# Transfers of keys, queries and contexts with 64 rows as their outermost count

**Profile.** One profiled execution on the slowest core, in us unless ns is written; L12 is line 12 of the kernel. 1 busy time (PEld: TensorE's weight loads), 2 busy tenths in 40 slices (PEclk: granted clock), 3 DMA queues, 4 the chain that ended last, 5 costly groups with the idle time before them and its releaser, 6 DMA issues.

```text
span 1403.1 us, 16363 instructions
## 1 busy us (share of the span) xinstructions
PE 1039.5 (74%) x5842; PEld 476.9 (34%) x5842; DVE 702.2 (50%) x1267; ACT 851.6 (61%) x1083; POOL 347.4 (25%) x318
## 2 busy tenths in 40 slices
PE   1677357659865778678769877478687689999998
PEld 0111012323223223322234233123242256666566
DVE  3111063315435374176347751768347488889620
ACT  0576347447854677567639876378578565765452
POOL 1000000101232231233223321333214134654500
PEclk7797779869977978789869999699789799999999
DMA  4251122212412132223221231224121232123220
GB/s 115 70 147 63 55 70 66 65 46 71 122 58 60 63 83 76 71 82 100 73 71 48 87 104 51 76 71 125 61 69 58 59 87 83 62 98 113 68 60 16
DMA packets 136380, 106.06 MB, mean 76 GB/s; under 512 B 88241, under 2 KB 103377, under 8 KB 136273
## 3 DMA queue, kind: packets, MB, share of 16 engines
q1 hardware_dynamic: 136128, 104.63, 24.3%
q10 hardware_dynamic: 144, 0.00, 0.0%
HBM read 75.25 MB, written 29.36 MB: 75 GB/s over the span
## 4 chain that ended last, share of the span: by engine, by line
PE 27%; DMA 22%; SPq 19%; DVE 12%; issue 10%; ACT 6%; POOL 3%; DVEq 0%; ACTq 0%; POOLq 0%
DMA R<-VD 14%; SPq L758 8%; PE PS L1463 5%; PE PS L1495 5%; ACT R L916 4%; PE PS L1622 4%; PE PS L1440 4%; DMA OD<-R 3%; PE PS L1610 3%; SPq L700 3%; DVE R L1263 2%; SPq L682 2%; DVE R L1254 2%; SPq L748 2%; PE PS L1566 1%
## 5 line engine op out<-in xcount | busy, mean ns | idle before, releaser
L916 ACT ACTIVATE R<-PS 128x1024 f32<-128x1024 f32 x512 | 488.3, 1034 | 230.5 <-PE PS L1440 227.0
L1463 PE MATMUL PS<-R 128*32 128x512 f32 x2048 | 316.0, 666 | 4.8 <-DVE R L1207 4.6
L1440 PE MATMUL PS<-RA 32*128 32x512 f32 x1024 | 194.1, 541 | 128.5 <-DMA RA<-QD 57.7
L1495 PE MATMUL PS<-RB,WR 128*128 128x512 f32 x640 | 199.0, 452 | 90.3 <-DVE RB L1219 28.2
L869 POOL TENSOR_TENSOR R<-R 128x512 f32<-128x512 f32 x128 | 186.6, 1463 | 290.6 <-ACT R L991 150.6
L1254 DVE TENSOR_TENSOR R<-R 128x512 f32<-128x512 f32 x128 | 105.0, 820 | 245.4 <-DMA R<-VD 241.0
L1440 PEld LDWEIGHTS PS<-RA 32*128 32x128 f32 x1024 | 75.5, 198 | 370.4 <-ACT R L916 172.2
L1263 DVE TENSOR_TENSOR_SCAN R<-R 128x512 f32<-128x512 f32 x128 | 187.8, 1467 | 3.2 <-DVE R L1254 0.3
L1495 PEld LDWEIGHTS PS<-RB,WR 128*128 128x128 f32 x640 | 127.7, 208 | 171.0 <-issue 35.4
L888 ACT ACT_TABLE_LOAD x109 | 139.8, 1283 | 74.6 <-PE PS L1495 44.2
L855 POOL TENSOR_TENSOR RB<-R,RB 128x512 fp32r<-128x512 f32 x48 | 68.6, 1430 | 232.2 <-DVE RB L1219 204.6
(11 more groups left out here) (123 smaller groups left out, 929.3 us busy)
## 6 DMA issues: line engine op xcount, KB each, us to landing
R<-VD SPq DMA_DIRECT2D x128, 256.0 KB
RA<-QD SPq DMA_DIRECT2D x32, 512.0 KB
QD<-RA SPq DMA_DIRECT2D x56, 256.0 KB, 4.2
RA<-QD SPq DMA_DIRECT2D x32, 256.0 KB
OD<-R SPq DMA_DIRECT2D x32, 256.0 KB, 3.7
R<-OD SPq DMA_DIRECT2D x128, 32.0 KB
R<-in_Wa SPq DMA_DIRECT2D x12, 256.0 KB, 3.4
R<-in_Wb SPq DMA_DIRECT2D x12, 256.0 KB, 3.9
```

The lines of the kernel that those rows point to most:

```text
L916: act.activation(PR[u % 4], bank(2 * s, 1024), ACT.Exp, scale=SC).then_inc(S["exp"], 1)
L1440: op = pe.matmul(bank(2 * s + h), exact(KS[k][p:p + 32, 128 * j:128 * j + 128]), exact(QS[k][p:p + 32, :]), start=True, stop=not guarded[0])
L1463: op = pe.matmul(bank(ob)[c:c + 32, :], VAF[b % 2][:, at:at + 32], PR[u % 4][:, 512 * h:512 * h + 512], start=(j == 0), stop=(j == 7), til ...
L1495: return pe.matmul(out_ap, w, x, **kw)
```

**Timings so far.**

| what | value |
|---|---|
| median of 3 runs | 1407.39 us (1406.44 to 1409.94) |
| profiled execution | 1404.88 us, span 1403.1 us |
| TensorE matmul busy | 1039.5 us (74%) |
| ScalarE busy | 851.6 us (61%) |
| VectorE busy | 702.2 us (50%) |
| 0 to 50 us | TensorE busy 12.38 us, DMA share 0.41 |
| 600 to 800 us | TensorE busy 160.65 us, granted clock 0.86, DMA share 0.23 |
| 1250 to 1403 us | TensorE busy 141.83 us, granted clock 1.00, DMA share 0.22 |

**Computes.**

```python
x = x + _L0_attn_ref(_layernorm(x), ...)   # 16 heads, exact softmax over 1024 keys
x = x + _L0_ffn_ref(_layernorm(x), ...)    # ternary weights, gates and two hidden levels
x = x + _L1_attn_ref(_layernorm(x), ...)   # gated linear attention: h = h*exp(g) + k v, o = q h
x = x + _L1_ffn_ref(_layernorm(x), ...)    # 3 of 8 zones for each sequence of 1024 rows
...
# inside _L0_attn_ref:
Q = Q.reshape(B * H, S, D); K = K.reshape(B * H, S, D); V = V.reshape(B * H, S, D)
scores = jnp.einsum('bqd,bkd->bqk', Q, K) / jnp.sqrt(jnp.float32(D))
attn = jax.nn.softmax(scores, axis=-1)
ctx = jnp.einsum('bqk,bkd->bqd', attn, V)
```

**Patch.** Each load of a pair's keys was one transfer whose outermost dimension counts 2 (two halves of the partitions, with the same source); it is now two transfers of 64 rows each. Queries likewise. The four context transfers of a pair had outermost counts of 2 and 64 rows inside; there are still four, each now with 64 rows outermost and two pieces of 64 elements inside. The bytes are the same. The counts awaited on the semaphores follow (32 becomes 64 for a pair), and so do those of the branch for very large scores. ORDER holds the same letters of each stream in another sequence.

```diff
 ORDER = (
-    "xxqxxxwxxxqxqxqxxxqxxxxxxxqxxxxxwxwxxwxxlxxxwxfxxxxxxlxwxxwxxxxxxxxxxxxxlfxwxpxxxqfxxlxxwxwwxxfwaxxx"
+    "qxxqqxwxxxxxxxxxxqxxxxxxlxxwqxxxxxxxxxxfxwxxxxxxxwxxxxxxxxxwlxlxxxxxxxxxwpfxxwwxxqxwxflxxxxxxxwxxxxx"
...
             def keys(n, k, landed):
-                sp.dma_start(words(KS[k][:, :]), bass.AP(QD.tensor, QD[1, n // 4, 2 * (n % 4), 0, 0, 0:1].offset,
-                                                         [[0, 2], [1024, 64], [1, 1024]])).then_inc(S[landed], 16)
+                for h in range(2):
+                    sp.dma_start(words(KS[k][64 * h:64 * h + 64, :]),
+                                 bass.AP(QD.tensor, QD[1, n // 4, 2 * (n % 4), 0, 0, 0:1].offset,
+                                         [[1024, 64], [1, 1024]])).then_inc(S[landed], 16)
 
             def queries(n, k, landed):
-                sp.dma_start(words(QS[k][:, :]), bass.AP(QD.tensor, QD[0, n // 4, 2 * (n % 4), 0, 0, 0:1].offset,
-                                                         [[512, 2], [1024, 64], [1, 512]])).then_inc(S[landed], 16)
+                for h in range(2):
+                    sp.dma_start(words(QS[k][64 * h:64 * h + 64, :]),
+                                 bass.AP(QD.tensor, QD[0, n // 4, 2 * (n % 4), 0, 0, 512 * h:512 * h + 1].offset,
+                                         [[1024, 64], [1, 512]])).then_inc(S[landed], 16)
...
                 for n, dst in enumerate((CT, DT)):
-                    for gg in range(2):
-                        at = 128 * q + 64 * gg
-                        sp.dma_start(dst[b % 2][:, at:at + 64],
-                                     bass.AP(OD.tensor, OD[b, q, 64 * gg + 8 * n, 0:1].offset,
-                                             [[16384, 2], [64, 64], [1, 64]])).then_inc(S["ctx_in%d" % (b % 2)], 16)
+                    for h in range(2):
+                        sp.dma_start(dst[b % 2][64 * h:64 * h + 64, 128 * q:128 * q + 128],
+                                     bass.AP(OD.tensor, OD[b, q, 32 * h + 8 * n, 0:1].offset,
+                                             [[64, 64], [32768, 2], [1, 64]])).then_inc(S["ctx_in%d" % (b % 2)], 16)
...
-                need.wait_ge("pair_in%d" % k, 32 * (pr // 3 + 1))
+                need.wait_ge("pair_in%d" % k, 64 * (pr // 3 + 1))
```

More of the change, by code:

```diff
@@ L41 @@
-    "sbsddstdsttbbdsssdrtdbrrdsssdssddrsbsdsstppstsssrdrsrprsdddsdddddsdtdsspptpddsdsssdpsstsdrddrtdsrsrs"
-    "sssdtstsdzdsssztdddssdrtsdrstdssddrtssddrddstddsstssssrsrzdssrdsrddddssssddssstddsdsdrtdssrdsdddssdd"
-    "dssdstdddttdtddtddddtddddtdtdddttddtdttdtddzdddzdztddddddddddddddddddddddddddddddddddddddddddddddddd"
+    "qxxqqxwxxxxxxxxxxqxxxxxxlxxwqxxxxxxxxxxfxwxxxxxxxwxxxxxxxxxwlxlxxxxxxxxxwpfxxwwxxqxwxflxxxxxxxwxxxxx"
+    "qxfxxxwwwaxxxxwxxwxaaxwawwxxaxxwxwlxxxwxxxxxxxxaxwxxxxxqxxwwaxxxbxxxxqxxqbbxbxxxbqbbxblbxqxbblbbbbbl"
@@ new lines @@
+    "bxxbxbfxbbfxbxbxffxxxbxxbxapppaxxpaqppxxprxasxxrxaxxrxxxxaxxarqsxsxbxlxxxssqsbrxxsfsxrqsqxxfxxxxssss"
+    "xxsxxxsbxsxsbxxlxsqbxbrbxbsssxxrxfxxxxsrslsrslxbsxxsfxbssbsbbsbbbxxrbbabbrqbxsxsarsrxsaxsbbxsaxxxxsx"
+    "qxxbxssaxxssbssxxrasxxssrxpqslpxpxsprsxprqpsxaxssxbfxxspsbsxbbbxsrbrxbbxxqxxxxbsxxxsslsfxxrsxsxbrbbb"
+    "xxblstxbbsxtqsxxssssrxsbfxxxxrssrxxrsxsslsbxtsxsxbsbsbxssttxxbrrsxxbfxsssxxxxaxbrssxtxxasxxxtxaxrxxs"
+    "xxaxxsxsbsstsalrsxpqsrpxtxxxpxxasprsxsaxpxpxfrsqxssspxqxsxsssxbxxrqsxxsqxrxbqxbrxxbxbbsxxslslxxxrsxt"
@@ new lines @@
+    "bssxxbsxlbxtssssbbfrbsrxxrbtbbbbsxtxbxsfssbbsbsssrfqxxaxbxasxxxaxxbtxxsxxasxsxbxtrxtsxblaxsxrfsxsxax"
+    "xtrsrxqsxpxtsxsstaxbtpsssbpsxrtxrqsxrxxxxrssxxsspspbqttxxpxxssxxsqbbxbsxspxxbxsbbsrlsxxsqxtrxsxxrsxr"
+    "xstxssssbllbsbsxssrrrxtbxfxsbfsstsbbbsrxxxsfstsbsxassbsbsrssxrxbstxxqxbxbxsaxrxxbaxstxxbsxsxrxxaxpsx"
+    "qsaxqslsxsxpxxasarxxbrxssxrxxsxrxsqsbpspxxqxppssqxsxxxsxxxbxtxspbsxstbrbrbsbrxxxxfsxxssxxsbxsfsrsxfl"
+    "xltlxxsbxbxbtbfsbbbbxxsssrsrtxrtsxsbxsstsxxtbbbarxxssbsxssxsbsrxrtxxxxsxrsrsxbxtsassaxbxxxxspsxstxxp"
@@ new lines @@
+    "sxsssprxaxtrrxxxsxfxrssxxsxxstlasxpppsxxsxxstxxpsasxstsrssxrsxfaxsxxxxxsxxfrxxtstrxsbstbxtxzbbszbbsb"
+    "btsfsbstdatrdrbsbbbdbzbbadbsdsdrdsdbasdssssbrsbasssbdrsarszdbsbdddsbadrsdsddadbbssrdsbsdssdbsdbdrrbs"
+    "dppdstddsddssrrbdtpbsdpbdpbpzddsdbdsdststpssbdsrssdsrdbtbtsrbssbsbssrsbtztdssdsrdstrdddsstsddrddsbbr"
+    "sstbssdtsbssdsbdrtddrrbdsssssrbdsssddssststddbsrsrdpdsptdsspsrsppptdsrssdsddptdssdsdtrdrrsdszstdsddt"
+    "rssddsddssszdsdstsddrdssddsrdrrsdszsssdstddtsssdsdrsrstdsrdssrsdsddsdddtsdtdssdssrdsdsdsrddtddsdsdss"
@@ L44 @@
+    "tdddstdddttddtdddtdddttddddtddddttddtdtdttztzzdddddddddddddddddddddddddddddddddddddddddddddddddddddd"
     "ddddd"
@@ L720, in guard @@
                     for n in range(3):
-                        inner.wait_ge("pair_in%d" % ((4 * b + n) % 3), 32 * ((4 * b + n) // 3 + 1))
+                        inner.wait_ge("pair_in%d" % ((4 * b + n) % 3), 64 * ((4 * b + n) // 3 + 1))
                     inner.wait_ge("k_out", 128 + 64 * b)
@@ L732, in guard @@
                         sp.dma_start(GD[d, i, :, :].rearrange("g (j q) -> (g j) q", j=8), words(MTs[0:64, i, :])).then_inc(S[g_in], 16)
-                    inner.wait_ge(g_in, 64 + 32)
+                    inner.wait_ge(g_in, 128 + 32)
                     inner.wait_ge("ones", 18)
@@ L742, in guard @@
                                                  [[2048, 4], [8192, 2], [1, 512]])).then_inc(S[g_in], 16)
-                    inner.wait_ge(g_in, 64 + 32 + 64)
+                    inner.wait_ge(g_in, 128 + 32 + 64)
             def finish(pr):
@@ L1200, in guard @@
                     dve.tensor_tensor(exact(MTs[0:64, 1, :]), MTr[0:64, :], exact(MTs[0:64, 0, :]), ALU.subtract).then_inc(g_dve, 2)
-                    inner.wait_ge("g_in%d" % b, 160)
+                    inner.wait_ge("g_in%d" % b, 224)
             def finish(pr):
@@ L1413, in maxima @@
                     if n < 48:
-                        need.wait_ge("pair_in%d" % k, 32 * (pr // 3 + 1))
+                        need.wait_ge("pair_in%d" % k, 64 * (pr // 3 + 1))
                     else:
-                        need.wait_ge("g_in%d" % b, 32)
+                        need.wait_ge("g_in%d" % b, 64)
                     if n >= 2:
@@ L1425, in maxima @@
                 need.wait_ge("g_dve%d" % b, 65)
-                need.wait_ge("g_in%d" % b, 160)
+                need.wait_ge("g_in%d" % b, 224)
             def scores(u):
```

**Outcome.** The kernel now needs 20.0% less time.

The kernel with the change takes 1125.73 us in the median (1124.51 to 1129.73, 4 runs), against 1408.66 us (1406.44 to 1410.94, 4 runs) for the kernel before beside it: a ratio of 0.7996, 95% interval 0.7971 to 0.8021. That is 283 us less, where 45 us had been forecast.

What follows compares the result with a forecast made beforehand. No engine was held full during attention; a chain through transfer landings and SyncE's ordered issues set the end. Gains of 30 and 20 us less 5 us gave 45 us, from 1407 to about 1362 us, range 1322 to 1397.

Steps and rivals of the forecast that it cites:

- The direction: Whole kernel: faster by over 0.3% with chance 0.88, within 0.3% 0.04, slower by over 0.3% 0.08.
- the cause named for it: Pair loads: an outermost count of 2 was read as giving the work to few of the 16 DMA engines.
- The start: First pair's load before TensorE begins: spread, its 768 KB lands in some 5 to 6 us, gaining about 12 us.
- all waits for pairs: TensorE's six waits for pairs, 57.7 us in all: 30 us off, the start's gain included.
- the second term: SyncE's held issues of context fetches and queries, about 112 and 42 us of the chain: 20 us counted as gain.
- The line that was blamed: Issue of context fetches on SyncE (L758): 8% of the chain, about 112 us, taken as held by full queues.
- The order: The remade ORDER of the streams: should fit the earlier landings, not counted by itself.
- the whole sum of 45: Total gain in us: 30 from pair waits plus 20 from issues minus 5 for added issues on SyncE.
- The rival: Spread transfers delay replicas VectorE awaits, 0.8 us in each of 37 cases, 30 us: about 1425 us; slower had chance 0.08.

**Why the prediction fell short.**

**The main cause.** Loads of a pair's keys and queries with an outermost count of 2 held up the transfers that SyncE issued behind them, and with these all that waited for them. With them alone put to 64 rows outermost the kernel took 1151.79 us, where the kernel before beside it took 1404.28: 252 us less, where the whole change won 283 (1125.73 against 1408.66). That it is the holding up of others, and not the pairs' own lateness, shows in a kernel that keeps the whole change and adds unused transfers of the same size: with a count of 2 it took 1425.27 us, with 64 rows outermost 1138.08. Nothing waited for the added ones before the end of the program, and TensorE waited only 22.3 us for pairs, while VectorE waited 238.7 us for replicas.

**The direction, and the cause named for it, held.** The forecast was faster, because a count of 2 uses few of the 16 DMA engines. Behind a load that was issued at 471.30 us in the kernel before, the DMA share was 0.13 from 474 to 482 us, about two engines of 16. The page DMA: Bandwidth & Descriptors of the Trainium skill, in its section on why a DMA increments its semaphore by 16, says that the number of engines is the largest up to 16 that divides the slowest dimension of both sides, and that they are the lowest-numbered ones. By that a count of 2 runs on two engines and a replica, with a count of 8, on eight that include those two. The trace agrees as far as it goes: besides the share of 0.13, a replica issued behind that pair at 472.41 us came at 492.87, one issued ahead of it at 470.67 was there by 475.36. Which engines a transfer used is not shown by any row.

**The start held.** The forecast took 12 us off the first pair's landing; TensorE's first scores began at 31.45 us instead of 42.69, 11.2 us earlier. (From the second issue to the first scores the forecast read 17.4 us; from the end of that issue, 25.37 us, it is 17.3.) Of all waits for pairs it took 30 us off 57.7; measured, 42 us went, to 15.7. Both are small beside the whole.

**The step that failed is the size of the second term.** The chain of work that ended last had SyncE's held issues in it, by the forecast's reading 112 us at the context fetches and 42 us at the queries. Only 20 us of this was counted, on the ground that replicas, scan and the ternary layer would soon meet their next limit. That limit was far off. In the chain of before, the landing of transfers and SyncE's issue had 41% together, about 575 us; in that of after they have 5%, about 56 us, and computing on TensorE took their place. Replicas were 14% of the chain, and VectorE waited 241.0 us for them; both numbers were in the forecast, but the wait only as something that the change might make worse, not as something that it would cure. It fell to 20.6 us. VectorE's wait for the weights of the ternary layer, which the forecast did not look at, fell from 95.8 to 10.4 us. The engines follow one common order, so a late replica stops the scan on VectorE, and what stands behind it on the others: where VectorE waited 15.56 us for the replica that came at 492.87 us, ScalarE stood 13.14 us and TensorE 12.62 us. ScalarE's wait for scores, which names TensorE and no transfer, fell from 227.0 to 110.1 us. It was 240.8 us with the unused transfers at a count of 2, and 115.3 with the same bytes 64 rows outermost.

**The line that was blamed was partly the wrong one.** The chain charged 8% to the issue of context fetches. With the contexts alone changed the kernel took 1354.26 us, 50 us less. With only the pairs changed, the untouched context fetches had a longest issue of 5.0 us instead of 12.0, and their issues 127.3 us in all instead of 245.6. About half of that time had been a queue behind the pairs.

**The order was put at nothing, and is not nothing.** The forecast said that it would fit the earlier landings, and did not count it. With the old transfers it costs 25 us (1429.25 us against 1404.28). On top of the new ones it wins about 19 us, nearly half of the whole sum of 45: the ratio to the kernel before is 0.8132 (0.8094 to 0.817) without it and 0.7996 (0.7971 to 0.8021) with it.

**The rival did not come.** It had the spread transfers get in the way of the replicas, and the kernel slower. Of that only a little shows: 768 KB more per pair, 64 rows outermost, cost about 1.3% over the change (a ratio of 0.8101 against 0.7996), and the wait for replicas was 35.8 us with them, against 20.6.

**What stays open.** A late replica is made of two parts, the time that SyncE was held at its issue and the time in which its pieces stood behind those of the pair. Both are seen at the replica that was issued behind a pair at 472.41 us: its issue took 9.82 us, and another 10.6 us passed before VectorE could use it at 492.87. No run takes the two apart, and no run puts the pairs on another issuing engine.

**What to carry to other kernels.**

Where the chain has large shares of DMA and of SyncE's issue, look at the issues that take 5 us and more and ask which transfer stands before them: the one with a small outermost count may pay little itself while those behind it in the queue pay. Price such a transfer by all waits for later transfers, here 241.0 us at the replicas and 95.8 us at the weights, and not only by the wait for its own data, here 57.7 us. When several transfers look guilty, mend the one with the most bytes at the smallest outermost count first, since the issue times of the others can shrink with it.

**What the runs showed of the hardware that was not expected.**

TensorE's matmuls became cheaper although the count stayed at 5842. Its busy time fell from 1039.5 to 1002.4 us, and the mean of a value matmul from 666 to 635 ns. The two pages' groups, of before and then of after:

```profile
L1463 PE MATMUL PS<-R 128*32 128x512 f32 x2048 | 316.0, 666 | 4.8 <-DVE R L1207 4.6
```

```profile
L1466 PE MATMUL PS<-R 128*32 128x512 f32 x2048 | 305.6, 635 | 4.2 <-DVE R L1210 2.3
```

The granted clock has two levels, 1.2 and 2.4 GHz, and the numbers here are means of stretches that hold both, in shares of 2.4 GHz. The mean rose together with the busy share, from 0.861 to 0.949 over the whole run. In the views by stretch, 0 to 1080 us of before (TensorE 70% busy) had 0.83, and 0 to 850 us of after (87% busy) had 0.94:

```profile
0.00:1080.00 1080.00, 755.04 (x4312) 294.49 (x4312) 500.04 (x967) 676.45 (x811) 231.43 (x226) 0.83 0.25 77
```

```profile
0.00:850.00 850.00, 739.50 (x4459) 290.08 (x4460) 513.51 (x994) 696.98 (x837) 236.84 (x229) 0.94 0.39 101
```

With fewer idle spells some 37 us of TensorE's busy time went as well, which no term of the sum had. The two kernels with unused transfers, whose matmuls are the same, differ in the same way: at a count of 2 the mean clock was 0.860, TensorE's busy time 1039.7 us and a value matmul 666 ns; with the same bytes 64 rows outermost it was 0.946, 999.6 us and 631 ns.
